# Another order of jobs within a cross-attention step of a four-block decoder kernel

### What is the reference?

```python
# block 0: self-attention ahead of this, then
h = _layernorm(x, ln2_w, ln2_b)
q = (h @ q_w + q_b).reshape(B, T, H, HD).transpose(0, 2, 1, 3)
k = (enc @ k_w + k_b).reshape(B, S, H, HD).transpose(0, 2, 1, 3)
v = (enc @ v_w + v_b).reshape(B, S, H, HD).transpose(0, 2, 1, 3)
attn = jnp.einsum('bhtd,bhsd->bhts', q, k) * scale
attn = jnp.where(enc_mask[:, None, None, :], neg, attn)
attn = jax.nn.softmax(attn, axis=-1)
ca = jnp.einsum('bhts,bhsd->bhtd', attn, v).transpose(0, 2, 1, 3).reshape(B, T, C)
x = x + ca @ out_w + out_b
# block 1: the same attention without norm and mask ahead of it; its output
# goes through a norm and an MLP (exact gelu), all added to x
```

### Which lines change?

In a cross step the two raw-score jobs of the next step (AM) leave the head of the step. The scores of the step itself (AX) come first, then the division of the step before (AN), then the first AM, then the key and query projections for three steps ahead (which stood behind the transposed maxima), then the second AM, the splits, the output projection, and last before the weighing the transposed maxima (AT). No job is added or left out. The step that borders on the next section is not touched.

```diff
--- before.py
+++ after.py
@@ -286,8 +286,6 @@
             for job in beside.get(place, ()):
                 put(*job)
 
-        if g + 1 < ASTEPS:
-            most(g + 1, 0, 1)
         score(g, 0)
         score(g, 1)
         if g == QSTEPS:
@@ -296,17 +294,21 @@
         if not first:
             divide(g - 1)
         extra("start")
+        if g + 1 < ASTEPS:
+            most(g + 1, 0)
+        if ask_next:
+            key(g + 3)
+            query(g + 3)
+        if g + 1 < ASTEPS:
+            most(g + 1, 1)
         if split_next:
             split_key(g + 2)
             split(g + 2)
-        if g + 1 < ASTEPS:
-            turn(g + 1)
-        if ask_next:
-            key(g + 3)
-            query(g + 3)
         if not first:
             project(g - 1)
         extra("mid")
+        if g + 1 < ASTEPS:
+            turn(g + 1)
         weigh(g, 0)
         extra("end")
```

### Where does the old version spend its time?

The page is one execution under the profiler, slowest core; times in us unless marked ns, Lnnn a source line. Parts: engine busy times, 40 slices in busy tenths (PEclk is TensorE's granted clock), DMA queues, the critical chain, the costliest instruction groups (busy, mean ns, idle before and its releaser), DMA issues.

```text
span 1024.1 us, 13864 instructions
## 1 busy us (share of the span) xinstructions
PE 905.7 (88%) x5276; PEld 547.8 (53%) x5276; DVE 658.0 (64%) x1159; ACT 463.2 (45%) x629; POOL 384.9 (38%) x324
## 2 busy tenths in 40 slices
PE   5899887778869999999999888789999999998886
PEld 2556544434535455555555686454555545556864
DVE  5868766664663766567566596647566575656953
ACT  5455454454514444545444344234445444443441
POOL 2242211110222555454555533025565454545420
PEclk9999999999978999999999899999999999998999
DMA  6000001003002000000000040000000000000000
GB/s 221 11 22 22 13 8 35 1 10 117 1 0 72 2 0 1 1 1 1 1 1 1 16 140 1 1 1 1 1 1 2 1 1 1 1 2 1 1 1 21
DMA packets 14302, 18.74 MB, mean 18 GB/s; under 512 B 1851, under 2 KB 11164, under 8 KB 14108
## 3 DMA queue, kind: packets, MB, share of 16 engines
q1 hardware_dynamic: 14236, 17.85, 5.7%
HBM read 14.58 MB, written 0.52 MB: 15 GB/s over the span
## 4 chain that ended last, share of the span: by engine, by line
PE 66%; DVE 22%; ACT 5%; issue 5%; POOL 2%; DMA 0%; SPq 0%; DVEq 0%; POOLq 0%
PE st L1045 12%; PE oacc L1061 11%; PE work L1002 5%; PE work L1019 4%; PE work L1323 3%; PE work L1009 3%; PE oacc L1082 3%; PE oacc L1300 3%; DVE mneg L1758 2%; DVE peak L1633 2%; DVE mneg L1699 2%; PE work L1166 2%; PE oacc L1312 2%; PE work L1113 2%; DVE rsum L1643 2%
## 5 line engine op out<-in xcount | busy, mean ns | idle before, releaser
L1758 DVE TENSOR_REDUCE mneg<-work 128x2 f32<-128x1024 f32 x128 | 156.1, 1222 | 97.7 <-PE work L1019 97.4
L1427 ACT ACTIVATE probs<-st 128x1024 f32<-128x1024 f32 x128 | 131.0, 1023 | 99.7 <-PE st L1045 99.7
L904 POOL TENSOR_TENSOR psum<-psum,probs 128x1024 f32<-128x1024 f32 x64 | 150.9, 2359 | 63.5 <-ACT probs L1427 59.8
L904 POOL TENSOR_TENSOR psum<-probs 128x1024 f32<-128x1024 f32 x32 | 76.2, 2381 | 198.7 <-ACT probs L1427 198.7
L1061 PE MATMUL oacc<-probs,v 128*64 128x512 f32 x512 | 137.4, 615 | 0.0
L1754 DVE TENSOR_TENSOR lo<-work,hi 128x1024 fp32r<-128x1024 f32 x32 | 39.2, 1225 | 70.0 <-ACT hi L1496 69.8
L1019 PE MATMUL work<-hi 64*128 64x512 f32 x256 | 64.1, 498 | 10.3 <-DVE lo L1754 6.3
L1699 DVE TENSOR_REDUCE mneg<-work 128x8 f32<-128x616 f32 (+4 forms) x55 | 50.9, 943 | 24.4 <-PE work L1236 13.6
L1002 PE MATMUL work<-hT,wa 128*128 128x512 f32 x128 | 65.2, 632 | 0.8 <-DVE x_res L1612 0.3
L1503 ACT ACTIVATE mrow<-work 65x512 fp32r<-65x512 f32 x32 | 19.0, 593 | 96.8 <-PE work L1028 96.8
L1485 ACT ACTIVATE probs<-work 77x1024 f32<-77x1024 f32 (+3 forms) x50 | 45.7, 926 | 36.8 <-PE work L1272 36.6
(11 more groups left out here) (230 smaller groups left out, 1916.3 us busy)
## 6 DMA issues: line engine op xcount, KB each, us to landing
kp<-k SPq DMA_DIRECT2D x32, 64.0 KB, 2.0
wa<-wts_in SPq DMA_DIRECT2D x2, 832.0 KB, 6.4
wb<-wts_in SPq DMA_DIRECT2D x1, 1344.0 KB, 11.5
rows<-rows_in SPq DMA_DIRECT2D x1, 896.0 KB, 6.7
w_l3m<-wts_in SPq DMA_DIRECT2D x1, 768.0 KB, 4.6
w_l2m<-wts_in SPq DMA_DIRECT2D x1, 768.0 KB, 4.1
ks<-k SPq DMA_DIRECT2D x32, 19.5 KB, 1.8
x_res<-x_in SPq DMA_DIRECT2D x2, 256.0 KB, 4.0
```

Source lines behind the costliest of these rows:

```text
L904: pool.tensor_tensor(total, one, probs2[:, u], ALU.add).then_inc(pair_added, 1)
L1427: act.activation(probs2[:, u], st[:, :, :], ACT.Exp, scale=HB ** -0.5).then_inc(st2_taken, 1)
L1758: dve.tensor_reduce(mneg[:, u, 0:HB + 1:HB], w[:, :, :], AX.X, ALU.max, negate=True).then_inc(work_free[it.slot], 1)
```

### What were the times without the change?

| | us |
|---|---|
| time, median of 3 runs (1022.25 to 1029.54) | 1022.77 |
| the profiled execution, its own time | 1025.94 |
| its span | 1024.1 |
| TensorE matmul busy | 905.7 (88%) |
| VectorE busy | 658.0 (64%) |
| ScalarE busy | 463.2 (45%) |
| GpSimd busy | 384.9 (38%) |

### What did the forecast say?

In some 14 steps TensorE and VectorE were taken to hand work over in a ring, neither full. Terms 0.7 + 3 + 1 - 1.5 = 3.2 us gained gave 1019.5 us, within 1010 to 1027.

### What happened to the run time?

Change in run time: +0.40%.

| | before | after |
|---|---|---|
| median, 20 runs each, us | 1025.3 | 1030.04 |
| lowest and highest, us | 1022.25, 1032.17 | 1025.97, 1035.32 |
| ratio to before, 95% interval | | 1.0040 (1.0022 to 1.0058) |
| span of the profiled execution, us | 1024.1 | 1029.8 |
| its granted TensorE clock | 0.964 | 0.958 |

The change made the kernel 0.4% slower, some 4 us. The 20 runs of before that stand beside it have a median of 1025.3 us, not the 1022.77 us of the first three.

A forecast was written before the change was run, and what follows sets the result against it.

The forecast's parts named there:

- The step that failed: Seven cross steps that project queries: each was given 0.1 us gained, 0.7 us in all.
- a new ring: Plain steps: first score waits for the query accumulator; division, maxima, split, ScalarE's copies 5.75 us, with handovers 6.1, against 6.23.
- The six steps without projections: Reordered steps without query copies: ring of division, maxima, addition and transposes shorter by up to 1 us, half counted, 3 us.
- 2.0 us wait for spread keys: TensorE's wait, met once: may shrink by 1 us, as scores now run ahead of it.
- The maxima behind other work of VectorE: Maxima stand behind "start" jobs and ahead of norm statistics: once or twice 0.8 us, together 1.5 us lost.
- the named danger: Turned maxima, now last, held up by "mid" jobs: about eight loaded steps wait about 1 us for first scores, 1031 us.

The follow-up runs named there:

- run 20: Not a run's label, but part of "run 20 times": the kernel after the change, executed 20 times, median 1030.04 us, ratio to before 1.0040.

### Why was the prediction wrong?

**The time.** Predicted were 3.2 us gained and 1019.5 us; measured was a ratio of 1.0040 (1.0022 to 1.0058), some 4 us lost, at 1030.04 us. It had put 78% on no change beyond 1%, which held; sign and range did not.

**The main cause.** The steps meant here are 8 to 15 and 16 to 23, the two cross-attentions. The key and query projections for three steps ahead were put between the two jobs that find the next step's maxima, and the loss hangs on that place: with both projections moved behind the splits in every step, and all else as in the change, the kernel took 1026.2 and 1026.3 us in two comparisons, as long as before (0.9998 and 0.9991). The part that can be followed through the engines lies where keys are projected too, in steps 8 and 16. There VectorE splits the keys of the step before only behind the second maximum, ScalarE can't copy the new keys out of PSUM until then, and TensorE's transposes of the maxima wait 1.1 and 2.0 us for that accumulator. With the key split alone moved ahead of the projections, the ratio to before was 0.9980 (0.9955 to 1.0006) in place of 1.0040, about 6 us (4.7 us between the medians, 1025.4 and 1030.0 us). Some 2 us of that are waits: the transposes waited 0.94 us for the maximum in place of 2.04 in step 16, and 0.2 in place of 1.15 in step 8.

**What of the cause is only argued.** The rest of the 6 us goes with the granted clock, 0.970 in place of 0.958 over the profiled executions. In both kernels that have the 2.0 us wait of step 16 and otherwise the order of the change, step 17 ran at a clock of 0.72 and 0.80 and took 9.3 and 8.5 us; in those without the wait it ran at 1.00 and took 8.0 to 8.1 us. Where the clock falls is not fixed by the wait: in one of the two the transposes and the weighing right behind it took 1.09 and 1.94 us, in the other 0.63 and 1.07. And one result stands against the two waits as the whole cause: with the projections moved behind the splits only in steps 8 and 16, step 16 was as short as with all of them moved (13.4 us), yet the kernel took 1029.7 and 1030.3 us, a ratio of 1.0028 both times. The reordered stretch had got shorter by 3.3 and 4.5 us in its two traces, but steps 18 and 20 ran at a clock of 0.87 and 0.88, with every projection late at 1.00, and why stays open.

**The step that failed.** The prediction saw that a new ring closes through the accumulator of the *query* projection (division, maxima, split, ScalarE's copies) and gave each of the seven steps that project queries 0.1 us gained, 0.7 us in all. It gave the two of them with keys the same term. The key copies' dependence on the key split, behind the second maximum, is in the listing of the kernel before; the prediction did not follow it. In place of 0.7 us gained, the traces have the seven steps (8 to 12, 16 and 20) some 4 us longer, step 16 alone 2.5 us. It should have asked of every job that was moved which buffers it holds and who empties them, not only which result it makes.

**Plain steps: mechanism right, gain nil.** The division leaves the maxima behind and the query accumulator closes a new ring: foretold, 6.1 us. Measured 6.24 against 6.23. The prediction had added 0.35 us for handovers to 5.75 us of work, which was too little: the second maximum waited another 0.74 us for its raw scores, which had to follow the query projection.

**The six steps without projections: sign wrong.** They were to give 3 us, since their ring of division, maxima and transposes is shorter. Added up over their stretches between weighings (steps 13, 14, 17, 18, 21, 22), they took 59.7 us before and 66.7 after, 7 us more, and still 64.6 with the key split moved up. In steps 14 and 18 the second raw scores wait 1.7 us each for the exponentials of a score that now stands ahead of them in the rotation of three accumulators, and those for a table load of ScalarE behind an exact gelu. More than half of the 7 us is clock: with the same order inside the step and a granted clock of 1.00, in other runs, step 14 took 12.1 us in place of 13.7, step 17 8.0 in place of 9.3 and step 21 8.0 in place of 9.0. The Trainium skill says, in "Perfetto Trace Analysis", section "Optimizing Tensor Performance", that independent matmul groups should rotate through PSUM banks so that emptying one overlaps the next group; in this trace that rotation is also what ties TensorE to ScalarE, 3.4 us in two waits, since its order is the order of the list.

**The two small terms.** TensorE's 2.0 us wait for spread keys, of which 1 us was to go, went whole; yet the step that had it took 13.2 us against 13.0, at a clock of 0.61 against 0.87. The maxima behind other work of VectorE were to cost 1.5 us; the transposes' waits for them rose by 2.0 us, from 2.5 to 4.5.

**Turned maxima last: the named danger was real and cancelled.** The strongest way to the other side was that scores would wait for the maxima's addition behind jobs at "mid", some 1 us in eight steps, 1031 us. Such waits came to 4.1 us in three places. With the transposes alone moved last in the kernel before, it was 0.36% slower (ratio 1.0005 to 1.0068). But with them moved back early in the changed kernel it took 1055.7 us, and with only the maxima late 1050.6 us. The two moves belong together: their sum is nil, and no single one can be judged by its own wait. That the 1031 us named for this danger is close to the measured time is luck; the time came by another road.

**What it left out: the clock.** From the weighing of step 8 to that of step 23, TensorE's idle time was 30.7 us before and 30.7 after, with the same 593 matmuls; the stretch grew by 8.3 us, with the granted clock at 0.90, not 0.97. Waits that vanish in one place and come up in another cancel in the sum of idle time and not in the time. Half came back right behind the last step: before, the 26.6 us up to the next block's second query and key projection ran at 0.63, after, in 22.3 us at 0.77. No row shows a cause for this second shift other than the order of the waits ahead of it, and none of the runs isolated it.

### What carries over to other kernels?

Where all engines walk one list and share a few PSUM buffers in turn, a moved job moves three things: its result, its buffer's place in the rotation, and the place of its emptying on the other engines; follow all three, in the odd steps (first of a section, with keys, with a table load) and not only in the plain one. When two moves are made together, try each alone and the pair: here they cost 2.6%, 0.4% and 0%. And a job that others' copies wait for, such as a short split, should not stand behind a reduction that waits for TensorE: moving one of 0.37 us was worth some 5 to 6 us here, with only some 2 us of it in the waits themselves. A profile is one execution: compare its stretches ahead of the first moved job too, which here differed by up to 1.7 us between kernels that are the same there.

### What did the runs show of the hardware that was not expected?

- The same program, run 20 times, spread over 1026.0 to 1035.3 us with mean granted clocks from 0.968 to 0.957. A line through the runs of one kernel falls by about 6 us for each 0.01 of clock (6.3 in the 20 runs after; 6.2 in 19 and in 23 runs of before).
- Order alone moved the mean granted clock in a repeatable way. With the projections late only in steps 8 and 16, the 12 runs of its second comparison lay between 0.958 and 0.960, the 29 of before beside them between 0.956 and 0.971 (mean 0.964), and the shorter step 16 did not show in the time.
- The lower clock level did not come at a fixed distance from a wait. Behind the same 2.04 us wait in the same order of jobs, the next two groups of matmuls took 1.09 and 1.94 us in one kernel and 0.63 and 1.07 us in another, where the lower level began later.
